# A graph network kernel: twenty of the 64 weight mixes move from the preparation into the GCN edge passes and the node pass between them

**Profiler page.** The page is one execution under the profiler, slowest core; times in us unless marked ns, Lnnn a source line. Parts: engine busy times, 40 slices in busy tenths (PEclk is TensorE's granted clock), DMA queues, the critical chain, the costliest instruction groups (busy, mean ns, idle before and its releaser), DMA issues. The chain is left out here.

```text
span 2961.4 us, 47567 instructions
## 1 busy us (share of the span) xinstructions
PE 2262.5 (76%) x11332; PEld 1763.9 (60%) x11332; DVE 1909.3 (64%) x4270; ACT 1190.8 (40%) x2201; POOL 1115.9 (38%) x1259
## 2 busy tenths in 40 slices
PE   5678875306899998969799979999609900599998
PEld 2345543103688886858588868888507700487886
DVE  7348012585677776868566644444689877666887
ACT  0223333304577776646455531111102233335776
POOL 2001113576555544858511132222000077433665
PEclk9798987555899999989899989999859955799999
DMA  7997896676666666868767752222004499656987
GB/s 214 236 248 216 242 277 210 202 215 182 182 203 197 202 195 166 160 126 160 168 231 243 247 177 87 85 85 85 18 21 142 135 348 346 220 163 200 274 268 228
DMA packets 283663, 562.94 MB, mean 190 GB/s; under 512 B 41862, under 2 KB 84490, under 8 KB 275258
## 3 DMA queue, kind: packets, MB, share of 16 engines
q1 hardware_dynamic: 222090, 418.77, 44.9%
q0 software_dynamic: 56832, 137.54, 19.2%
q10 hardware_dynamic: 4656, 5.64, 0.7%
HBM read 395.21 MB, written 193.51 MB: 199 GB/s over the span
## 5 line engine op out<-in xcount | busy, mean ns | idle before, releaser
L1221 PE MATMUL pM<-w_hi,xT_hi 128*128 128x512 f32 (+1 forms) x1766 | 738.7, 418 | 2.6 <-DVE xT_lo L1521 1.9
L1224 PE MATMUL pM<-w_hi,xT_lo 128*128 128x512 f32 (+1 forms) x1766 | 697.0, 395 | 0.0
L1223 PE MATMUL pM<-w_lo,xT_hi 128*128 128x512 f32 (+1 forms) x1766 | 695.7, 394 | 0.0
L1114 POOL DMA_INDIRECT rows<-rows_r,last_D x316 | 342.8, 1085 | 428.6 <-DMA rows_r<-rows 340.1
L1224 PEld LDWEIGHTS pM<-w_hi,xT_lo 128*128 128x128 f32 x1766 | 334.7, 190 | 79.5
L1221 PEld LDWEIGHTS pM<-w_hi,xT_hi 128*128 128x128 f32 x1766 | 335.6, 190 | 63.1 <-DVE xT_lo L1521 4.2
L1223 PEld LDWEIGHTS pM<-w_lo,xT_hi 128*128 128x128 f32 x1766 | 336.8, 191 | 58.0
L1209 PE MATMUL pT<-ident,rows 128*128 128x128 f32 x1112 | 164.5, 278 | 233.7 <-DMA rows<-rows_x,gather_D 189.4
L1184 POOL TENSOR_TENSOR rstd<-ve,half 128x1 f32<-128x1 f32 x316 | 207.9, 658 | 348.1 <-DVE ve L1618 346.1
L1452 ACT ACTIVATE rows<-y,nb,rstd 128x512 f32<-128x512 f32 x316 | 254.4, 806 | 124.8 <-DMA rows_x<-rows 63.2
L1209 PE MATMUL pT<-ident,y 128*128 128x128 f32 x656 | 134.8, 326 | 213.1 <-ACT y L1417 208.9
(11 more groups left out here) (287 smaller groups left out, 4132.9 us busy)
## 6 DMA issues: line engine op xcount, KB each, us to landing
rows<-rows_x SPq DMA_DIRECT2D x316, 256.0 KB, 3.7
bases<-in_L_gnn_basis_dram SPq DMA_DIRECT2D x64, 960.0 KB, 10.4
rows_x<-rows SPq DMA_DIRECT2D x237, 256.0 KB
rows_r<-rows SPq DMA_DIRECT2D x80, 256.0 KB
low_bc<-in_x_dram SPq DMA_DIRECT2D x79, 256.0 KB, 10.8
rows<-in_x_dram SPq DMA_DIRECT2D x79, 256.0 KB, 2.8
rows_a<-rows SPq DMA_DIRECT2D x79, 256.0 KB, 2.7
rows<-rows_a SPq DMA_DIRECT2D x79, 256.0 KB, 2.6
```

The lines of the kernel that those rows point to most:

```text
L1114: pool.indirect_dma_start(out=tile[:, ring.slot(p, step), 0:width], out_offset=None, in_=source, in_offset=bass.IndirectOffsetOnAxis(ap=ta ...
L1221: nc.tensor.matmul(dst[:, 0:width], hi[:, at], high_w(k), start=begin and k == 0, stop=False, skip_group_check=not begin)
L1223: nc.tensor.matmul(dst[:, 0:width], hi[:, at], low_w(k), start=False, stop=False, skip_group_check=not begin)
L1224: last = nc.tensor.matmul(dst[:, 0:width], lo[:, at], high_w(k), start=False, stop=k == k_tiles - 1, skip_group_check=not begin)
```

**Old kernel.**

| | before |
|---|---|
| median of 3 runs | 2967.53 us (2964.41 to 2972.69) |
| profiled execution, its own time | 2963.2 us |
| span of the profile | 2961.4 us |
| PE busy | 2262.5 us (76%) |
| DVE busy | 1909.3 us (64%) |
| ACT busy | 1190.8 us (40%) |
| POOL busy | 1115.9 us (38%) |
| DMA | 562.94 MB, mean 190 GB/s |
| last copy of a mixed chunk starts at | 468.4 us |
| N2's stores are issued from | 569.2 us to 677.2 us |
| first load of N3 | 743.3 us |

**Task.**

```python
def rgcn_gate_layer(x, row, col, edge_type, basis, att, gate_w, root, bias):
    w = jnp.einsum('rb,bio->rio', att, basis)      # (2, 512, 512) from (30, 512, 512)
    x_j = x[col]
    msgs = []
    for r in range(NUM_RELATIONS):
        gate = jax.nn.sigmoid(x_j @ gate_w[r, :, 0])
        msgs.append(gate[:, None] * x_j @ w[r])
    msg = jnp.where((edge_type == 0)[:, None], msgs[0], msgs[1])
    agg = jax.ops.segment_sum(msg, row, num_segments=x.shape[0])
    return agg + x @ root + bias

x = _layernorm(x + _L0_gnn_ref(x, ...))   # GCN: x @ W1, edges, relu, edges, @ W2, normalise
x = _layernorm(x + _L1_gnn_ref(x, ...))   # RGCN: layer 1 with basis1, relu, layer 2 with basis2
x = _layernorm(x + _L2_gnn_ref(x, ...))   # attention
x = _layernorm(x + _L3_gnn_ref(x, ...))   # SAGE
```

**Change tried.** The preparation mixes 44 chunks: all 32 of layer 1 and 12 of layer 2. The other 20 are mixed in the second block, one for every eight steps, counted through E1, N2 and E2 (steps 0, 8, ..., 152 of 157). SyncE loads a chunk at its step as four DMAs of 120 x 512 into the row buffers that these passes leave unused; TensorE multiplies it seven steps later (in N2, where it has no other work, as soon as it is loaded), ScalarE copies it a step after that and stores every second one. The weights that E4 uses and the gate of E3, loaded in E1, N2 and E2 so far, are loaded at N3's start, behind a wait for the last mixes (SyncE: the last two stores landed and all twenty products done; TensorE: all twenty copies done). The loops of E1, N2 and E2 that take part are unrolled in the program.

```diff
--- before.py
+++ after.py
@@ -16,6 +16,10 @@
 S_TILES = D_TILES + 2
 NO_ROW = D_TILES * 128
 MIX_D, MIX_S, MIX_PLACE = 5, 10, 12
+QUARTERS, CHUNK = 4, 2048
+CHUNKS = DM // QUARTERS * DM // CHUNK
+MIXES, PREP_MIXES = 2 * CHUNKS, 44
+LATER_EVERY = 8
 TILES_BY = {"D": 34, "S": 42, "ids": 48}
 WIDE = S_TILES * 128 + 4
 
@@ -139,13 +143,10 @@
         ps_xT, ps_h = bank("ps_xT"), bank("ps_h")
 
 
-        QUARTERS = 4
         K = BASES * QUARTERS
-        CHUNK = 2048
-        CHUNKS = DM // QUARTERS * DM // CHUNK
         bases = sb("bases", [K, 2, CHUNK])
         mixed = sb("mixed", [128, 2, 2, 512])
-        factors = sb("factors", [K, 2, 32])
+        factors = P.factors
         factors_zeroed, factors_loaded = sem("factors_zeroed"), sem("factors_loaded")
         bases_loaded = [sem(f"bases_loaded{s}") for s in range(2)]
         mix_done, mix_copied = sem("mix_done"), sem("mix_copied")
@@ -167,7 +168,7 @@
 
             if c < ET // 2:
                 return MIX_PLACE + c + 1
-            return MIX_PLACE + ET // 2 + (c + 1 - ET // 2) * (2 * CHUNKS - MIX_PLACE - ET // 2) // (NODE_STEPS - ET // 2)
+            return MIX_PLACE + ET // 2 + (c + 1 - ET // 2) * (PREP_MIXES - MIX_PLACE - ET // 2) // (NODE_STEPS - ET // 2)
 
 
         RAW, COUNT_D, WEIGHED, COUNT_S, PREFIX, SHIFTED, ORDER_D, ORDER_S, TURNED = range(1, 10)
@@ -445,7 +446,7 @@
                     keep_mix(k)
             scale_h(NODE_STEPS - 1)
             for slot in range(2):
-                act.wait_ge(mix_stored[slot], 64 * (2 * CHUNKS // 4))
+                act.wait_ge(mix_stored[slot], 64 * (PREP_MIXES // 4))
 
         @block.gpsimd
         def _(pool):
@@ -643,7 +644,7 @@
             view = [basis[layer].rearrange("b (s i) o -> (b s) (i o)", s=QUARTERS) for layer in range(2)]
 
             def load_bases(k):
-                if k >= 2 * CHUNKS:
+                if k >= PREP_MIXES:
                     return
                 if k >= 2:
                     sp.wait_ge(mix_done, k - 1)
@@ -828,7 +829,10 @@
         bqkv = res[:, 0:3, :]
         gate = {"E3": agg2[:, 0:RELATIONS, :], "E4": res[:, 0:RELATIONS, :]}
         prod = sb("prod", [128, DM])
-        srow = sb("srow", [HEADS, D_TILES * 128])
+        score_room = sb("score_room", [128, D_TILES * 128])
+        srow = score_room[0:HEADS, :]
+        mixed = score_room[:, 0:4 * 512].rearrange("p (s c n) -> p s c n", s=2, c=2)
+        bases = rows[0:BASES * QUARTERS, 2:4, :, :]
         scores = sb("scores", [128, 2, HEADS])
         att = sb("att", [HEADS, 2, 128])
         z = sb("z", [128, 4])
@@ -854,6 +858,9 @@
         spare_filled = sem("spare_filled")
         bank_set, root_set = Tally(sem("bank_set"), ("N5", "N7")), sem("root_set")
         gates_loaded = sem("gates_loaded")
+        bases_in = [sem(f"bases_in{s}") for s in range(2)]
+        later_mixed, later_copied = sem("later_mixed"), sem("later_copied")
+        later_stored = [sem(f"later_stored{s}") for s in range(2)]
         banks_written = sem("banks_written")
         x1_turned, x1_high, x1_split = sem("x1_turned"), sem("x1_high"), sem("x1_split")
         root_done, root_copied = sem("root_done"), sem("root_copied")
@@ -962,11 +969,61 @@
         def need_weights(pe, count):
             pe.wait_ge(w_low, count)
 
+        LATER = MIXES - PREP_MIXES
+        STEPS_BEFORE = {"E1": 0, "N2": D_TILES, "E2": D_TILES + NODE_STEPS}
+
+
+        def later_due(p, step):
+
+            at = STEPS_BEFORE[p] + step.c
+            return at // LATER_EVERY if at % LATER_EVERY == 0 and at // LATER_EVERY < LATER else None
+
+        def load_bases(sp, m):
+
+            if m >= 2:
+                sp.wait_ge(later_mixed, m - 1)
+            q = (PREP_MIXES + m) % CHUNKS
+            rows_of = par.basis[1].rearrange("b (s i) o -> (b s) (i o)", s=QUARTERS)
+            for j in range(4):
+                at = q * CHUNK + j * 512
+                sp.dma_start(bases[:, m % 2, j, :], rows_of[:, at:at + 512]).then_inc(bases_in[m % 2], 16)
+
+        def mix(pe, m):
+
+            pe.wait_ge(bases_in[m % 2], 64 * (m // 2 + 1))
+            if m >= 2:
+                pe.wait_ge(later_copied, m - 1)
+            for j in range(4):
+                last = nc.tensor.matmul(pM[32 * j:32 * j + 32, 2 + m % 2, :], P.factors[:, 1, :], bases[:, m % 2, j, :],
+                                        start=True, stop=True)
+            last.then_inc(later_mixed, 1)
+
+        def keep_mix(act, m):
+
+            slot, c = m // 2 % 2, m % 2
+            if c == 0 and m >= 4:
+                act.wait_ge(later_stored[slot], 64 * (m // 4))
+            act.wait_ge(later_mixed, m + 1)
+            nc.scalar.activation(mixed[:, slot, c, :], pM[:, 2 + m % 2, :], ACT.Copy).then_inc(later_copied, 1)
+            if c == 1:
+                act.wait_ge(later_copied, m + 1)
+                q = (PREP_MIXES + m) % CHUNKS // 2
+                view = X.mixed[1].rearrange("m (q c j n) -> m q c j n", c=2, j=4, n=512)
+                for j in range(4):
+                    to = view[:, q:q + 1, :, j, :].rearrange("m a c n -> m (a c) n")
+                    act.dma_start(to, mixed[32 * j:32 * j + RELATIONS * QUARTERS, slot, :, :]).then_inc(later_stored[slot], 16)
+
         def load_weights(sp, p):
 
             at = NAMES.index(p)
             upto = min(len(WEIGHTS), 2 + sum(NAMES.index(w[0]) <= at for w in WEIGHTS))
             done = 0 if not at else min(len(WEIGHTS), 2 + sum(NAMES.index(w[0]) < at for w in WEIGHTS))
+            if p in ("N2", "E2"):
+                upto = min(upto, 4)
+            if p == "N3":
+                done = 4
+                for slot in range(2):
+                    sp.wait_ge(later_stored[slot], 64 * len(range(2 * slot + 1, LATER, 4)))
             for n in range(done, upto):
                 if n >= 2:
                     sp.wait_ge(w_low, n - 1)
@@ -1019,8 +1076,10 @@
         def _(sp):
             for p, n in PASSES.items():
                 edge = p[0] == "E"
-                if p in ("E1", "E3"):
-                    reader = "E3" if p == "E1" else "E4"
+                if p == "N3":
+                    sp.wait_ge(later_mixed, LATER)
+                if p in ("N3", "E3"):
+                    reader = "E3" if p == "N3" else "E4"
                     if p == "E3":
                         wait(sp, RES_USED["N3"].through("N3"))
                     sp.dma_start(gate[reader].rearrange("p a n -> p (a n)"),
@@ -1079,13 +1138,21 @@
                         pipelined(sp, n, (0, load), (0, load_residual), (7, store), (10, store_root))
                     else:
                         pipelined(sp, n, (0, load), (RESIDUAL[p], load_residual), (STORE_LAG[p], store))
+                elif p in ("E1", "E2"):
+                    def load_due(step, p=p):
+                        if later_due(p, step) is not None:
+                            load_bases(sp, later_due(p, step))
+                    unrolled(n, (0, load_due), (0, store))
                 elif p == "N2":
+                    def load_due(step, p=p):
+                        if later_due(p, step) is not None:
+                            load_bases(sp, later_due(p, step))
                     sp.wait_ge(consts_loaded, 6 * 16)
                     sp.dma_start(X.r5[NO_ROW:, :], bff[0:1, :]).then_inc(bias_row, 16)
                     for table in (X.a1, X.x1):
                         for m in range(2):
                             sp.dma_start(table[N + 128 * m:N + 128 * (m + 1), :], b2[:, :]).then_inc(spare_filled, 16)
-                    pipelined(sp, n, (0, load), (STORE_LAG[p], store))
+                    unrolled(n, (0, load), (0, load_due), (STORE_LAG[p], store))
                 elif p in SCATTERED:
                     pass
                 elif p in LOADS:
@@ -1332,8 +1399,16 @@
                     nc.tensor.transpose(pM[:, 4 + s2, 0:HEADS], att[:, s2, :], P.ident[0:HEADS, 0:HEADS])\
                         .then_inc(att_T.sem, 1)
 
-                if p in ("E1", "E2"):
-                    pipelined(pe, n, (0, turn), (1, turn_back))
+                def mix_due(step, p=p):
+                    if later_due(p, step) is not None:
+                        mix(pe, later_due(p, step))
+
+                if p == "E1":
+                    unrolled(n, (0, turn), (1, turn_back), (7, mix_due))
+                    for c in range(NODE_STEPS):
+                        mix_due(Step(c), "N2")
+                elif p == "E2":
+                    unrolled(n, (0, turn), (1, turn_back), (7, mix_due))
                 elif p == "E5":
                     pipelined(pe, n, (0, turn_pair), (1, qkv), (2, turn_scores))
                 elif p == "E6":
@@ -1342,6 +1417,7 @@
                     pipelined(pe, n, (0, turn), (2, dense))
                 elif p == "N3":
                     pe.wait_ge(consts_loaded, 6 * 16)
+                    pe.wait_ge(later_copied, LATER)
                     for m in range(2):
```

(9 more changed lines are left out.)

**Outcome.** Run time went up by 1.5%.

The changed kernel takes 3012.14 us (median of 4 runs, 3007.01 to 3017.31) against 2967.67 us before: a ratio of 1.0148, 95% interval 1.0125 to 1.0172, or 44.5 us slower. The profiled execution of after took 3017.31 us, its span is 3015.2 us; that of before is 2961.4 us, so the two traces are 53.8 us apart and overstate the 44.5 us of the medians: the profiled execution of after was the slowest of its four.

The account below looks back on a forecast made before the run. DMA engines and TensorE were taken as both nearly full at the preparation's end, TensorE as nearly setting the pace in E2. A 42 us gain less 29 us given back made 13 us faster, 2954 us, range 2928 to 2982.

Parts of the forecast that it names:

- forecast gain of 13 us: Whole kernel: 42 us gained less 29 us given back, 13 us faster at 2954 us; chance of faster 0.52.
- the gain of the preparation: End of preparation: twenty mixes leave, saving 23 us of matmul, 15 us of bases waits, 4 us of x waits; 42 us.
- What the chunks' transfers cost in the new place: E1, N2, E2: chunk loads, 3.6 us each, 72 us in all, use idle DMA time; slower gathers cost 8 us.
- TensorE's part in E1 and E2: E1 and E2: ten mixes at half clock, about 2 us each, most of it on the path; 16 us given back.
- The head of N3: N3's start: waits behind the last mix's store and 2.5 MB of weights and gates loaded there; 5 us given back.
- The hope on the fast side: E1 and E2: a busier TensorE may be granted the full clock, ending nearer 2930 us; no chance of its own.
- The rival that was named: E1, N2, E2: each load delays gathers by its full 3.6 us, 72 us not 8; half hidden, 2982 us; slower 0.22.

**Why the prediction was wrong: the transfers were not hidden.**

The kernel went from 2967.7 to 3012.1 us; 2954 us was forecast, within 2928 to 2982. The main cause of the slowdown is the transfer of the twenty 983 KB chunks in passes that wait for one small transfer after the other. With 112 of the 120 rows left out of eighteen of the twenty loads, and every DMA, product and copy kept, the kernel took 2966.4 us instead of 3012.1, and the node pass N2 134.7 us instead of 162.4 (128.9 before the change). That run is also only level with the kernel before: with the transfers nearly gone the forecast gain of 13 us still wasn't there, because a second step had failed, the gain of the preparation.

- **What the chunks' transfers cost in the new place (the step that failed).** The prediction counted 3.6 us of transfer a chunk, saw DMA shares of 0.64 to 0.69 with about 85 us idle, and put the slowdown of the gathers at 8 us for E1, N2 and E2 together. N2 alone grew by 33.5 us for ten chunks. 27.7 us of that, 2.8 us a chunk, went away with the rows. E1, N2 and E2 proper grew by 19.2 + 33.5 + 16.2 = 68.9 us, and 6.8 + 27.7 + 14.4 = 48.9 of it went away in the same run, though it still loaded E1's first two chunks in full. So the term of 8 us measured some 49 us or more. The idle DMA time wasn't free for a burst: when the same loads were spread as one quarter every two steps, the DMA share in N2 rose from 0.77 to 0.87, N2 fell to 144.4 us and the kernel to 2984.8 us, still 17 us above before. About 18 of N2's 33.5 us are thus the burst, some 10 the transfers even when spread, and 5.8 stay with hardly any bytes of the chunks; this last figure is net of a 1 MB weight load that the change moved from N2's head to N3. Why a delay isn't made up again is a reading of the trace: the gathers have four buffers, each is issued when VectorE has freed one, and GpSimd is busy 88 of 129 us in N2 issuing them. No run gave them more buffers.
- **How the chunk delays the others.** Two ways, both seen. In SyncE's own queue stores and tiles of h stand behind it: VectorE waited 11.3 us for stores in N2, a wait that wasn't there before, and with the loads moved to ScalarE's queue it was gone and N2 took 152.9 us (on another chip, whose kernel before was 6 us faster). And the gathers, which come from GpSimd's queue, landed in 4.6 us instead of 3.4, and in 5.0 with the chunks in ScalarE's queue. The shape of the load matters: with rows of 8 KB in one DMA instead of rows of 2 KB in four the gathers landed in 5.4 us, N2 took 176.1 us and the kernel 3044.1. The Trainium skill, "DMA: Bandwidth & Descriptors", section "Queues, rings and completion order", says that each engine "round-robins between the queue rows it has work for, at *packet* granularity". The trace agrees as far as it goes: gathers in a queue of their own were delayed, and more so by one DMA with longer rows. How many rows make a packet no run here shows. The Trainium skill, same page, section "Issuing engines are not separate DMA queues", says that starting DMAs from several engines "will only save the time on the sequencer it takes to initiate the DMA". Here moving the chunks to ScalarE's queue saved more: N2 was 9.5 us shorter, with an 11.3 us wait for stores gone, while with all issues, products and copies kept and nearly all bytes left out N2 was only 5.8 us above before.
- **TensorE's part in E1 and E2.** The prediction put 16 us on ten mixes at half clock, about 2 us each, most of it on the path. The size of one was right (1.94 us in N2), the path was not: in E2, with few rows loaded and all the mixing kept, the pass took 63.9 us from its first gather to its last copy, against 62.1 before and 78.3 after, so its five mixes cost about 1.8 us there, net of a 1 MB weight load that the change took from E2's head. With loads kept and products and copies left out, E2 gave back 3.4 us. In E1 the split stays open: neither run took away the loads of its first two chunks, or more than one of its five mixes. ScalarE's waits for gathers in E1 went from 8.6 to 23.3 us, and to 18.2 with few rows, which points at the transfers there too.
- **The gain in the preparation (the second step that failed).** Forecast 42 us, measured 25.4, and up to 29.1 in the other traces on the same chip with the same preparation. The matmuls did what was forecast (36.1 to 12.8 us), and the waits for bases and for x, 29.2 us, went wholly. But TensorE, now earlier, met others: 22.4 us for ScalarE's scaled tile of h where it had been 2.9, and 7.8 us for VectorE's operands of the second ordering. The sum of TensorE's waits for data went only from 36.6 us (225 to 480 us) to 34.5 us (225 to 455 us). The longest, 14.3 us, came while the sorted ids were being spread to all partitions: ScalarE waited 15.6 us for a store of h to land. This is read from the traces; no run took that broadcast away.
- **The head of N3.** Forecast 5 us for the wait on the last mix and the 2.5 MB moved there, measured 7.5 (15.4 against 7.9 us from E2's last copy to N3's first sum). 6.2 of them lie before N3's first load, while SyncE waits for the last mix's stores and issues the weight loads. The turn stayed at 15.1 us when hardly any bytes of the chunks were loaded, so it comes with those waits and the weights and gate moved there, not with the chunks' bytes.
- **The clock.** The hope on the fast side, that a busier TensorE would be granted the full clock in E1 and E2, came partly (a mean of 0.59 and 0.62 in place of 0.50). Both passes grew all the same, by 19.2 and 16.2 us, with ScalarE waiting 23.3 and 37.0 us for gathers. What the clock gave back no run shows.
- **The rival that was named** had the mechanism: the passes are held by their gathers, and each load delays them by its full 3.6 us, 72 us in all. Its forecast of 2982 us took half of that as hidden, and the other terms as they stood. Put in at its full price, the same sum would give about 3018 us, near the measured 3012, but partly by luck: it holds 16 us for TensorE of which E2's half wasn't seen, and a gain of 42 us. The traces add up as 25.4 us gained, 68.9 us given back in the passes, 7.5 us at the turn and 2.8 us behind it, whose cause is open: +53.8 us, against 44.5 us by the medians.

**What to carry to other kernels.**

An idle share of the DMA engines is not room for a bulk load when the stage waits for each small transfer in a short ring: price the load near its full transfer time, bytes over the rate that a saturated stretch shows (here 3.6 us a chunk, 2.8 of them measured in N2), and look for a stage that doesn't wait for small transfers instead. If a bulk load must go there, cut it into small pieces and spread them over the steps, which brought the most here, and try it in another queue than the one in which the stage's own stores stand. Even then it cost more here than it gained: no variant that loaded all the bytes was faster than the kernel before. And when a wait is taken from a full engine, look for the wait that stands right behind it before booking the whole sum.

**What the hardware showed that was not expected.**

The shape of a background load changes what it costs the others, at equal bytes. For 983 KB a chunk and the same steps, N2 took 176.1 us with rows of 8 KB in one DMA, 162.4 with rows of 2 KB in four, and 152.1 with rows of 1 KB in eight (a run on another chip, whose kernel before was 6 us faster; its time for the whole kernel is not clearly below that of the four). Spreading the four over eight steps gave 144.4 us and raised the rate of the pass from 228 to 257 GB/s. Row length and number of DMAs were changed together, so which of the two does it is not settled by these runs.
